# Rolling the normalization stages of a two-layer transformer block by block over three engines

**Trace summary.** How to read it: one execution, slowest core, us unless ns; L and a number is a source line. 1 busy time by engine, 2 the same in 40 slices (tenths; PEclk the granted TensorE clock), 3 DMA queues, 4 the chain that set the end, 5 groups by cost and what they waited for, 6 DMA issues and landing times.

```text
span 1522.9 us, 30375 instructions
## 1 busy us (share of the span) xinstructions
PE 1248.8 (82%) x9504; PEld 632.5 (42%) x9505; DVE 1063.4 (70%) x1971; ACT 846.9 (56%) x1364; POOL 361.0 (24%) x409
## 2 busy tenths in 40 slices
PE   6289999999999999999753299289997986899892
PEld 3022222222222222232252288245556532788861
DVE  7599999999999999998053044769997410344456
ACT  5068888888888888888631055332224442455441
POOL 5100000000000000000133544156660177344420
PEclk9589999999999999999865599679997898899996
DMA  5200000000000000040750122500000011122141
GB/s 177 94 23 23 23 23 21 15 15 19 22 22 22 23 22 22 23 155 11 137 114 21 44 59 59 191 1 0 1 0 1 9 49 52 49 59 59 55 129 65
DMA packets 54966, 72.67 MB, mean 48 GB/s; under 512 B 8556, under 2 KB 42604, under 8 KB 54360
## 3 DMA queue, kind: packets, MB, share of 16 engines
q1 hardware_dynamic: 45544, 50.12, 10.5%
q0 software_dynamic: 8464, 20.96, 5.7%
q10 hardware_dynamic: 864, 0.26, 0.1%
HBM read 41.66 MB, written 29.34 MB: 47 GB/s over the span
## 4 chain that ended last, share of the span: by engine, by line
PE 45%; issue 14%; ACT 13%; POOL 10%; DMA 9%; DVE 7%; SPq 1%; ACTq 1%; DVEq 0%; POOLq 0%
PE sums L783 13%; ACT xa L1106 10%; PE pair L753 7%; PE pair L806 7%; POOL sorted_rows L679 6%; DMA routed_outputs<-arena,home 5%; PE pair L930 4%; PE pair L986 4%; DMA sorted_rows<-xb 3%; POOL arena L711 2%; PE pair L941 2%; DVE arena L1278 2%; PE pair L1012 2%; DVE arena L1346 1%; ACT o_rows L1060 1%
## 5 line engine op out<-in xcount | busy, mean ns | idle before, releaser
L1278 DVE TENSOR_REDUCE arena<-pair 128x2 f32<-128x1024 f32 x512 | 610.5, 1221 | 48.4 <-PE pair L753 34.7
L1106 ACT ACTIVATE xa<-pair 128x1024 f32<-128x1024 f32 x512 | 519.6, 1021 | 119.5 <-PE pair L806 111.0
L783 PE MATMUL sums<-xa,arena 128*32 128x256 f32 x4096 | 329.7, 394 | 11.0 <-ACT o_rows L1060 8.8
L753 PE MATMUL pair<-arena 48*128 48x512 bf16 x1024 | 203.3, 395 | 46.2 <-DMA arena<-split_parts 20.1
L1170 ACT ACTIVATE arena<-pair,arena 128x128 f32<-128x128 f32 x440 | 125.4, 368 | 196.9 <-PE pair L930 196.9
L806 PE MATMUL pair<-arena 50*128 50x512 bf16 x1024 | 201.5, 390 | 9.4 <-DMA arena<-max_store 7.3
L930 PE MATMUL pair<-arena 128*128 128x128 f32 x880 | 128.1, 290 | 21.9 <-DVE arena L1491 16.0
L783 PEld LDWEIGHTS sums<-xa,arena 128*32 128x32 f32 x4096 | 81.1, 108 | 155.5 <-issue 146.5
L687 POOL DMA_INDIRECT routed_outputs<-arena,home x110 | 106.4, 967 | 163.0 <-DVE arena L1495 160.2
L806 PEld LDWEIGHTS pair<-arena 50*128 50x128 bf16 x1024 | 49.1, 92 | 206.9 <-issue 118.6
L608 POOL CAST arena<-arena 128x16 bf16<-128x16 f32 x32 | 6.3, 196 | 509.9 <-DVE arena L1286 509.9
(11 more groups left out here) (198 smaller groups left out, 1318.0 us busy)
## 6 DMA issues: line engine op xcount, KB each, us to landing
arena<-sorted_rows SPq DMA_DIRECT2D x112, 64.5 KB
sorted_rows<-xb POOLq DMA_DIRECT2D x4, 1548.0 KB, 17.2
arena<-split_parts SPq DMA_DIRECT2D x64, 96.0 KB
arena<-routed_outputs SPq DMA_DIRECT2D x24, 256.0 KB, 3.4
w_s<-in_w SPq DMA_DIRECT2D x2, 2064.0 KB, 7.8
arena<-split_parts SPq DMA_DIRECT2D x64, 64.0 KB
w_s<-in_w SPq DMA_DIRECT2D x2, 2048.0 KB, 12.5
split_parts<-xa SPq DMA_DIRECT2D x8, 384.0 KB, 3.8
```

The source lines that it names most:

```text
L753: last = mm(pairs[pair][:, u, :], q_rows[r][at, t, m * P:(m + 1) * P], k_rows[r][at, t, half * BLOCK:(half + 1) * BLOCK], start=True, stop ...
L783: last = mm(sums_bank[VPAD * h:VPAD * (h + 1), cols], v_quad[r][:, kt, h, :], probs[:, (2 * a + t) % 4, u, cols], start=kt == 0 and part = ...
L1106: nc.scalar.activation(probs[:, (2 * a + t) % 4, :, :].rearrange("p u n -> p (u n)"), pairs[score_pair(first, 2 * a + t)][:, :, :].rearran ...
L1278: nc.vector.tensor_reduce(half_max[r][:, m, 2 * t:2 * t + 2, half:half + 1], pairs[pair][:, :, :], AX.X, ALU.max, negate=True)\
```

**Timings so far.**

| what | us |
|---|---|
| median of 3 runs | 1524.34 |
| profiled execution, its span | 1524.9, 1522.9 |
| busy: TensorE, VectorE, ScalarE, GpSimd | 1248.8, 1063.4, 846.9, 361.0 |
| `mix(0)`: last `mixed` write to last logits | 758.6 to 810.2 |
| `combine(0)`: first VectorE sum to last copy of ScalarE | 965.1 to 994.7 |
| `mix(1)`: last `mixed` write to last logits | 1145.6 to 1186.5 |
| six shared blocks on TensorE, beside routing and scatter | 1186.5 to 1283.7 |
| last scatter DMA lands, first expert rows loaded | 1295.9, 1297.7 |
| `combine(1)`: first VectorE sum to the span's end | 1471.7 to 1522.9 |
| one shared block on TensorE (the seventh) | 1464.4 to 1478.2 |
| GpSimd add of 128x512 float32 (L667), mean | 1.23 |

**Computes.**

```python
x = L0_attn_hidden_states                          # (4, 1024, 128) float32, 4096 tokens
x = _layernorm(x + _L0_attn_ref(x, ...))           # softmax attention, 16 heads of 8, then @ Wo.T + bo
x = _layernorm(x + _L0_ffn_ref(x, ...))            # top-1 of 8 experts, 128 -> 512 -> 128
x = _layernorm(x + _L1_attn_ref(x, ...))           # causal linear attention, 16 heads, then @ W_out
x = _layernorm(x + _L1_ffn_ref(x, ...))            # top-2 of 8 experts + mean of 2 shared experts
```

**Modification.** In four places the two sets of four become one loop over eight blocks, in which each engine works at different blocks of the same pass. The normalization is split: of the four tiles of a block VectorE normalizes one, and ScalarE the other three, as rstd * x + shift, where VectorE makes shift = -mean * rstd; both write straight to where the rows are kept, and TensorE transposes from there, so `keep_block`, the second transposed copy of `mix(1)` and the `stage` copies of `mix(0)` are gone (the attention writes `mixed` in the order that the transposes read). The residual of layer 0 is loaded into `v_all` after its last use in the attention, while the last quad of heads is still running, and GpSimd adds `bo` ahead of the padding DMAs. Seven shared blocks instead of six go beside the scatter of layer 1. In `combine(1)` GpSimd multiplies the first expert's rows by their gate and adds the shared output, and VectorE adds the second expert's rows.

```diff
-EARLY_SHARED = BLOCKS // 2 - 1
+EARLY_SHARED = BLOCKS - 1
+        mixed_quads = mixed[:, :].rearrange("p (k c) -> p k c", k=KT)
+        residual = v_all
@@ sync
             attend(14, 0, ahead=False)
+            sp.wait_ge(v_staged.sem, v_staged.done(QUADS - 1))
+            for g in range(BLOCKS):
+                sp.dma_start(residual[:, g * BLOCK:(g + 1) * BLOCK].rearrange("p (t d) -> p t d", d=D),
+                             x[:, g * BT:(g + 1) * BT, :]).then_inc(res_in[g], 16)
             attend(15, 0, more=False, ahead=False)
-            sp.wait_ge(av_done.sem, av_done.done(STEPS * QUADS - 1))
-            with sp.Fori(0, BLOCKS // SET) as j:
...
@@ gpsimd, after the attention and ahead of the padding
+            pool.wait_ge(late_in, LATE_IN)
+            for g in range(BLOCKS):
+                pool.wait_ge(res_in[g], 16)
...
+                nc.gpsimd.tensor_tensor(res, res, bo_r[:, :].unsqueeze(1).to_broadcast([P, BT, D]),
+                                        ALU.add).then_inc(res_ready.sem, 1)
@@ gpsimd, at the end
+            for g in range(BLOCKS):
+                p = g % SET
+                pool.wait_ge(y_in[1][p].sem, y_in[1][p].done(g // SET))
+                pool.wait_ge(sy_kept.sem, sy_kept.done(max(g, EARLY_SHARED - 1)))
...
+                nc.gpsimd.tensor_tensor(own, yg[p][:, 0], gate[0][:, g * BT:(g + 1) * BT].unsqueeze(2).to_broadcast([P, BT, D]),
+                                        ALU.mult).then_inc(y_gated, 1)
+                pool.wait_ge(y_gated, 1 + g)
+                nc.gpsimd.tensor_tensor(sum_b[p], sum_b[p], shared_y[:, g * BLOCK:(g + 1) * BLOCK], ALU.add)                    .then_inc(y_step.sem, 1)
@@ tensor
                 turn_mixed(0)
+                turn_mixed(1)
                 project(0)
-                turn_mixed(1)
-                turn_normed(0)
-                project(1)
-                route_block(0)
-                turn_normed(1)
-                route_block(1)
+                for g in range(BLOCKS + 2):
+                    if g + 2 < BLOCKS:
+                        turn_mixed(g + 2)
+                    if g + 1 < BLOCKS:
+                        project(g + 1)
+                    if g >= 2:
+                        route_block(g - 2)
+                    if 1 <= g <= BLOCKS:
+                        turn_normed(g - 1)
...
-            for g in range(2 * EARLY_SHARED, BLOCKS):
-                shared_block(g, g % 2)
+            shared_block(BLOCKS - 1, 1)
+            turn_shared(BLOCKS - 1, 1)
@@ scalar
-            def keep_block(n, to, g, p):
-                act.wait_ge(normed[n].sem, normed[n].done(g))
...
+            def norm_apply(n, tiles, g, p):
+
+                act.wait_ge(shift_ready[n].sem, shift_ready[n].done(g))
+                for t, own in list(enumerate(tiles))[1:]:
+                    last = nc.scalar.activation(own, sum_b[p][:, t * D:(t + 1) * D], ACT.Identity,
+                                                scale=rstd[p][:, t:t + 1], bias=shift[p][:, t:t + 1])
+                last.then_inc(normed[n].sem, 1)
...
+                for g in range(BLOCKS + 2):
+                    if g + 2 < BLOCKS:
+                        turn_out_block(g + 2)
+                    if g >= 2:
+                        keep_turned(g - 2)
+                    if 1 <= g <= BLOCKS:
+                        norm_apply(2 * l, [xa_rows[:, (g - 1) * BT + t, 0:D] for t in range(BT)], g - 1, (g - 1) % SET)
+                    if g < BLOCKS:
+                        root(2 * l, g, g % SET)
@@ vector
+                stt(shift[p][:, :], mv[p][:, :, 0], -1.0, rstd[p][:, :], ALU.mult, ALU.mult).then_inc(shift_ready[n].sem, 1)
+
+            def norm_first(n, to, g, p):
+                ts(to, sum_b[p][:, 0:D], mv[p][:, 0, 0:1], rstd[p][:, 0:1], ALU.subtract, ALU.mult)\
+                    .then_inc(first_normed[n].sem, 1)
+
+            def norm_step(n, g, sum_up, first):
+
+                if g < BLOCKS:
+                    sum_up(g)
+                    norm_stats(n, g, g % SET)
+                if g:
+                    norm_shift(n, g - 1, (g - 1) % SET)
+                if g < BLOCKS:
+                    norm_mean(n, g, g % SET)
+                if g:
+                    norm_first(n, first(g - 1), g - 1, (g - 1) % SET)
...
-            combine(1, 0)
-            shared_blocks(EARLY_SHARED)
-            dve.wait_ge(sy_kept.sem, sy_kept.done(BLOCKS - 1))
-            combine(1, 1)
+            for g in range(BLOCKS + 1):
+                combine(1, g)
+                if g == SET:
+                    shared_blocks(EARLY_SHARED // 2, (1,))
```

More of the change, by code:

```diff
@@ L238, in program @@
         rstd = [sb(f"rstd{p}", [P, BT]) for p in range(SET)]
+        shift = [sb(f"shift{p}", [P, BT]) for p in range(SET)]
         home = [sb(f"home{p}", [P, 1], I32) for p in range(TILE_SET)]
@@ L288, in program @@
         taken[0] = 0
-        res_b, xT_b, sum_b, norm_b, mix_b, mixT_b = ([part(BLOCK) for p in range(SET)] for _ in range(6))
+        xT_b, mixT_b, sum_b, norm_b = ([part(BLOCK) for p in range(SET)] for _ in range(4))
         taken[0] = 0
@@ L337, in program @@
         o_turned, o_recip, mixed_ready = event("o_turned", "pe"), event("o_recip", "dve"), event("mixed_ready", "dve")
-        res_in, res_ready = landed("res_in", "sp", 1, SET), event("res_ready", "pool", SET)
-        staged = event("staged", "dve", SET)
+        res_in, res_ready = [sem(f"res_in{g}") for g in range(BLOCKS)], event("res_ready", "pool", SET)
         turned = events("turned", "pe", BLOCKS, credit=SET)
@@ L375, in program @@
         y_in = [landed(f"y_in{l}_", "sp", SLOTS[l], SET) for l in range(2)]
-        y_step = event("y_step", "dve", SET)
+        y_step = event("y_step", "pool", SET)
+        y_gated = sem("y_gated")
         x2_turned, x2T_kept = event("x2_turned", "pe", SET), event("x2T_kept", "act", SET)
@@ L392, in program, with turn_to, mix_bank @@
         rank_banks = (banks[0:2], banks[6:8])
-        def mix_bank(j, p):
-            return banks[p if j else SET + p]
+        def turn_to(g):
+            return banks[g % 2]
+        def mix_bank(g):
+            return banks[2 + g % 6]
         block = ctx.enter_context(nc.Block())
@@ L659, in _ @@
             set_homes(0)
[L662 to L668, removed]
             def scatter(l):
@@ L854, in _, with turn_block @@
             pe.wait_ge(mixed_ready.sem, mixed_ready.done(HALVES * QUADS - 1))
-            def turn_block(to, block):
-                for t in range(BT):
-                    last = nc.tensor.transpose(to[:, t * P:(t + 1) * P], block[:, t * P:(t + 1) * P], ident[:, :])
-                return last
+            def turn_block(to, tiles):
+                for t, own in enumerate(tiles):
+                    last = nc.tensor.transpose(to[:, t * P:(t + 1) * P], own, ident[:, :])
+                return last
@@ L861, in mix, with tiles_at @@
+            def tiles_at(memory, first):
+                return [memory[:, first + t * P:first + (t + 1) * P] for t in range(BT)]
             def mix(l):
[L863 to L897, removed]
+                w_o, kept_T = (wo_s, wout_s)[l], (xT_out, xT_kept)[l]
@@ new lines, in turn_mixed, with project @@
+                def turn_mixed(g):
+                    if l:
+                        own = tiles_at(mixed, g * BLOCK)
+                    else:
+                        b, half = divmod(g, HALVES)
+                        own = [mixed_quads[:, half * BT + t, b * D:(b + 1) * D] for t in range(BT)]
+                    if g >= 2:
+                        pe.wait_ge(turn_out[l].sem, turn_out[l].done(g - 2))
+                    turn_block(turn_to(g), own).then_inc(turned[l].sem, 1)
+                def project(g):
+                    pe.wait_ge(turn_out[l].sem, turn_out[l].done(g))
+                    if g >= 6:
+                        pe.wait_ge(logit_ready[l].sem, logit_ready[l].done(g - 6))
+                    for t in range(BT):
+                        last = mm(mix_bank(g)[:, t * D:(t + 1) * D], mixT_b[g % SET][:, t * P:(t + 1) * P], w_o[:, :],
+                                  start=True, stop=True)
+                    last.then_inc(projected[l].sem, 1)
@@ new lines, in turn_normed, with route_block @@
+                def turn_normed(g):
+                    pe.wait_ge(normed[2 * l].sem, normed[2 * l].done(g))
+                    pe.wait_ge(first_normed[2 * l].sem, first_normed[2 * l].done(g))
+                    turn_block(mix_bank(g), [xa_rows[:, g * BT + t, 0:D] for t in range(BT)]).then_inc(x_turned[l].sem, 1)
+                def route_block(g):
+                    pe.wait_ge(kept_T.sem, kept_T.done(g))
+                    normed_T = tiles_at(xT_all, g * BLOCK) if l else tiles_at(xT_b[g % SET], 0)
+                    for t in range(BT):
+                        last = mm(mix_bank(g)[:, t * EXPERTS:(t + 1) * EXPERTS], normed_T[t], router_w[l][:, :],
+                                  start=True, stop=True)
```

(152 more changed lines are left out.)

91 lines of the change are left out of this document (33 added, 58 removed).

**Forecast.** Four stages run one after the other, with VectorE's 2.8 to 3.0 us a block pacing the rolled mixes, so savings come off the span: 18 + 8 + 3 + 16 = 45 us less, 1480 us, range 1467 to 1497.

**Effect.** Run time went down by 2.5%.

The changed kernel took 1486.06 us, the median of four runs (1484.84 to 1488.10), against 1524.57 us of the kernel before on the same chip: a ratio of 0.9745 (95% interval 0.9732 to 0.9758), 38.5 us less. The profiled execution's span is 1484.7 us, against 1522.9. Cut at the same points of both timelines, the span parts as follows.

The account below looks back on a forecast made before the run.

Parts of the forecast that it names:

- The attention stays as it is: Attention: outside the change, so no saving was counted; the change acts only on four stages run one after the other.
- `mix(0)` saves 18 us, `mix(1)` 8: Normalization stages: mix(0) from 51.6 us to 33 to 34 without the residual wait, mix(1) from 40.9 to about 33.
- The pace behind both: Rolled loops of mix(0) and mix(1): a block takes 2.8 to 3.0 us of VectorE, eight blocks 23 us.
- my estimate of VectorE's own work: Rolled mix, per block: 0.69 + 0.86 + 0.36, a quarter of 1.11, some 0.6 for the rest: 2.8 to 3.0 us.
- `combine(0)` saves 3 us: combine(0): VectorE sheds three quarters of an apply per block, but ScalarE's apply stands in the drain: 3 us less.
- The seventh shared block costs nothing: Before layer 1's experts: 13.8 us plus some 2 where about 14 lie free; at most 2 us late, no net change.
- The half clock that I meant to avoid: TensorE before layer 1's experts: at half clock before; with the seventh block it begins the experts at full clock.
- `combine(1)` saves 16 us: combine(1): less waiting, shared work, gated sums and apply on VectorE; 51.2 us become about 35, 16 less.
- 6.98 for the wait: combine(1): VectorE no longer waits 6.98 us for the square root behind the second late shared block.
- 2.6 for the shared work: combine(1): half of the shared work in VectorE's queue goes, 2.6 us.
- 9.1 for eight gated sums: combine(1): VectorE loses one of two gated sums per block, 1.14 us each.
- some 5 for the apply less the shift: combine(1): VectorE loses most of the apply per block, less the new shift; no separate size given.

**Why the prediction was right in its total and wrong in several of its terms.**

The forecast was 1480 us, 45 less than before, within 1467 to 1497; measured were 1486.06 us, 38.5 less (ratio 0.9745, interval 0.9732 to 0.9758). The main cause of the gain is the new place of residual, bias and padding: the residual of layer 0 is loaded while the attention's last quad of heads runs, and GpSimd adds the bias before it issues the padding DMAs. Put alone into the kernel before it gives 21.2 us, and taken back out of the changed kernel it costs 23.4 (a gain of 15.1 us is left of 38.5). Most of the rest comes from rolling the two `mix` stages, 7.8 and 6.5 us. The seventh early shared block and the new end together give 2.7 us: 8.9 less at the end, against 6.2 more in front of it.

- **The attention stays as it is.** This step failed, to the good. The attention ended 10.1 us earlier, at 748.5 us instead of 758.6. Before, the first two padding DMAs (1548 KB each) were issued at 724.8 us, together with the small DMAs that bring the last quad's row maxima (2 KB each); TensorE waited 7.3 us for those, and its granted clock was 0.50 from 730 to 740 us and 0.86 in the next ten, where it is 1.00 in the changed kernel. The eight bias adds now stand before the padding and push it to 733.9 us. With the first padding round alone moved back ahead of the adds, TensorE waited 7.0 us again, the attention ended at 758.4, and the kernel took 1495.91 us, 9.9 more than the changed kernel in the profiled spans. The Trainium skill, page DMA: Bandwidth & Descriptors, section Queues, rings and completion order, says that each DMA engine goes round robin between the queues that have work, packet by packet; the trace agrees in so far as the small DMAs needed some 7 us more and not the 20 us that the padding round lasted (724.74 to 745.17 us in the kernel with the padding put back).
- **`mix(0)` saves 18 us, `mix(1)` 8.** The first was right as a sum: 51.6 us became 33.4. Of the 18.2, 10.4 come from the residual (41.2 us with that part alone) and 7.8 from the loop over eight blocks with its split normalization; those two were not tried apart. TensorE's granted clock was 1.00 from 750 to 770 us, most of the rolled loop, where it had been 0.50 to 0.51 from 770 to 790 us in the kernel before; what the clock alone gave is not shown. `mix(1)` gave 6.5. The pace behind both was wrong: I had VectorE set it, at 2.8 to 3.0 us a block, and in the middle of the loop it was 3.40. TensorE's transposes waited for ScalarE's three applies, which stood in ScalarE's program behind two copies, of which the first waited for TensorE's transposes. With the first copy moved behind the applies a block took 2.63 us, and each stage was 3 us shorter in the profile, though the timed runs of that kernel (1486.07 us) show no gain of the whole beyond their interval. That pace is also below my estimate of VectorE's own work, since small instructions in a row overlap by some 0.1 us each (starts 0.79 us apart for a statistics group shown as 0.87 long).
- **`combine(0)` saves 3 us.** It saved 1.0: 28.6 us instead of 29.6. VectorE's step is 2.87 us there (six steps between the sums at 938.80 and 955.99), and the last block then goes through square root, apply, transpose and copy one behind the other for 6 us, with TensorE at a granted clock of 0.50, 1.2 GHz. The term was 2 us too large; which part of the stage holds them was not tried.
- **The seventh shared block costs nothing.** It cost 6 to 7 us in front. The forecast let that block end 2 us late at most and the experts begin at full clock. They began 3.7 us later after the last logits than before: TensorE's last matmuls of the block ran until 1263.9 us, and its first transpose for the experts came at 1266.18, behind VectorE's part of that block. They then took 2.5 us more. About 1 us of that is the first group of matmuls, which started 1.9 us after the first transpose instead of 0.9, as VectorE's copy came late; the rest is open. The half clock that I meant to avoid was there as before: although TensorE had worked until 1263.9 us, the granted clock was 0.88 from 1260 to 1270 us and 0.77 in the next ten, and the experts' first group of eight matmuls took 2.08 us, as in the kernel before, against 1.15 later. The block still pays: with six early blocks, and all else as in the change, the kernel took 1494.09 us, and its end 62.1 us against 49.6.
- **`combine(1)` saves 16 us.** It saved 8.9 over the whole end, and 11.2 from the first sum. The gains that the forecast names add up to more than its 16: 6.98 for the wait, 2.6 for the shared work, 9.1 for eight gated sums, and some 5 for the apply less the shift make 24, so 8 us were taken off without a reason. The wait of 6.98 us for the square root went, as forecast, but by the seventh early block alone: rolled with two late blocks it was 10.65 us, and the end took 62.1 us, more than the 58.5 of the kernel before. Taking one of two gated sums off VectorE, the largest term, did not help: GpSimd's passes took 1.04 to 1.27 us, as forecast, but VectorE's other sum took 2.98 to 3.68 us instead of 1.14 in four of eight blocks, because GpSimd was then working on SBUF. With GpSimd's passes given back to VectorE the kernel took the same time (ratio 0.9751 against 0.9745), two passes at 18.2 us against one beside GpSimd at 17.3. The Trainium skill, page SBUF — State Buffer, section Who interferes with whom, says that a VectorE instruction with two SBUF inputs contends with a GpSimd instruction that reads SBUF, that one in a 2-port mode does too, and that whoever issues first keeps the shared ports for its whole instruction while the other blocks. The trace agrees: the two-input sums are stretched, the float32 tensor-scalar goes from 0.32 to 1.02 us, and the statistics, with one input, stay at 0.87 for a group under a GpSimd pass. Which of the two engines had issued first in each case is not shown.

That the total came out in the range is in part luck: 10 us that were not foreseen stand against some 7 too many at the end, 6 for the seventh block and 3 to 4 in `mix(1)` and `combine(0)`.

**What to carry to other kernels.**

A wait that the profile puts down to a small DMA points at what else was issued in that moment: moving bulk traffic that nobody needs soon past the last small transfer on the critical path was worth 10 us here. Before work goes from VectorE to GpSimd, ask whether the work that VectorE keeps reads two SBUF operands; here it did, the pass handed over came back as stretched instructions, and the relief was 0.9 us of 9. When a loop is rolled over three engines, write down the ring of waits that the program orders make between two engines, as it can be longer than the work of the busiest one. And look at how much work an engine has ahead of the first result that it must wait for: with two late blocks the rolled end waited 10.65 us for its first square root, behind two blocks of sums, where the end in sets of four waited 6.98, behind four.

**What the runs showed of the hardware.**

VectorE's sum of four 128x128 float32 tiles with two SBUF inputs took 1.14 us alone and 2.98 to 3.68 us (4.74 in the kernel with the late residual) under GpSimd's passes of 128x512, while GpSimd's own passes stayed at 1.04 to 1.27 us in the changed kernel: in this stretch it was VectorE that stood. Four DMAs of 2 KB, issued 0.1 us after two of 1548 KB on another queue, kept TensorE waiting for 7.0 us; with the large ones issued at 733.86 us, 9.8 us behind the small ones, that wait was not there.
